# Second layer's attention: output products ahead of the scores within a step

### Which function is being tuned?

```python
scores = jnp.einsum('bqhd,bkd->bhqk', q_full, k_full) * sm_scale
scores = jnp.where(causal[None, None], scores, jnp.finfo(scores.dtype).min)
attn = jax.nn.softmax(scores, axis=-1)
o_ckv = jnp.einsum('bhqk,bkr->bqhr', attn, ckv)
```

### Which lines change?

Within a step the outputs of tile s - 3 (or of the head before) are issued ahead of the scores of tile s and of the row scores. Nothing else is touched; waits, buffers and counts stay.

```diff
                     for s in range(NC):
                         if s == 0:
                             pe.wait_ge(d["k_rest_done"], 2 * b + 2)
+                        if s >= LAG:
+                            outputs(h, s - LAG)
+                        elif behind:
+                            outputs(h - 1, s - LAG + NC)
                         scores(h, u, s)
                         if ahead:
                             for r in AHEAD.get(s, ()):
                                 row_scores(h + 1, r)
-                        if s >= LAG:
-                            outputs(h, s - LAG)
-                        elif behind:
-                            outputs(h - 1, s - LAG + NC)
                         if ahead and s == 10:
                             turn_shift(h + 1)
```

### What does the profiler show before the change?

How to read it: one execution, slowest core, us unless ns; L and a number is a source line. 1 busy time by engine, 2 the same in 40 slices (tenths; PEclk the granted TensorE clock), 3 DMA queues, 4 the chain that set the end, 5 groups by cost and what they waited for, 6 DMA issues and landing times. The chain is left out here.

```text
span 2638.8 us, 39493 instructions
## 1 busy us (share of the span) xinstructions
PE 2137.4 (81%) x10923; PEld 1380.1 (52%) x10988; DVE 1313.8 (50%) x2944; ACT 1157.1 (44%) x2316; POOL 698.6 (26%) x800
## 2 busy tenths in 40 slices
PE   5877889999871228899985468999988899997798
PEld 2542222323241114788865234777765477776587
DVE  5777778878127003344432566454424544542543
ACT  1663677767610001222221123777733477774222
POOL 1331000000011750000001662666630066663100
PEclk7785899999855557999997678999989899998899
DMA  7900000000101520677764320010110001012000
GB/s 216 260 1 1 1 0 0 0 0 0 36 1 38 177 74 8 200 224 224 224 182 130 87 77 25 24 31 25 25 27 0 1 23 29 23 30 76 0 17 16
DMA packets 186659, 167.16 MB, mean 63 GB/s; under 512 B 18787, under 2 KB 172949, under 8 KB 186326
## 3 DMA queue, kind: packets, MB, share of 16 engines
q1 hardware_dynamic: 175510, 139.42, 18.5%
q0 software_dynamic: 9696, 26.75, 3.1%
q10 hardware_dynamic: 1376, 0.02, 0.0%
HBM read 96.15 MB, written 61.60 MB: 60 GB/s over the span
## 5 line engine op out<-in xcount | busy, mean ns | idle before, releaser
L2404 POOL TENSOR_TENSOR w_rest<-work,w_head 128x512 fp32r<-128x512 f32 (+3 forms) x384 | 394.8, 1034 | 274.7 <-ACT w_head L2361 238.5
L725 DVE TENSOR_REDUCE half_max<-m_ps 128x1 f32<-128x512 f32 x512 | 319.8, 684 | 71.0 <-PE m_ps L645 69.5
L2266 DVE TENSOR_REDUCE piece_max<-m_ps 128x1 f32<-128x512 f32 (+3 forms) x384 | 202.8, 552 | 251.6 <-PE m_ps L2191 189.3
L782 ACT ACTIVATE weights<-s_ps 128x512 f32<-128x512 f32 x512 | 265.1, 605 | 71.0 <-PE s_ps L664 70.4
L2361 ACT ACTIVATE w_head<-work 128x512 fp32r<-128x512 f32 (+3 forms) x384 | 201.4, 525 | 105.2 <-PE o_ps L2227 98.6
L645 PE MATMUL m_ps<-kT,qT 96*128 (+1 forms) x512 | 211.8, 416 | 13.9 <-ACT weights L782 5.5
L664 PE MATMUL s_ps<-qT,kT 99*128 (+1 forms) x512 | 195.0, 391 | 20.9 <-ACT weights L782 20.6
L2357 ACT ACTIVATE work<-s_ps 128x512 f32<-128x512 f32 (+3 forms) x384 | 187.3, 488 | 51.8 <-PE s_ps L2215 24.6
L974 PE MATMUL ex_up_ps<-rowsT,ex_wgv 128*128 128x256 f32 (+1 forms) x768 | 179.0, 383 | 2.7 <-DMA ex_wo<-in_L_ffn_wo_dram 1.9
L2227 PE MATMUL o_ps<-w_head,lat_head 128*128 128x512 f32 (+3 forms) x384 | 172.8, 450 | 0.3 <-POOL w_rest L2404 0.3
L974 PEld LDWEIGHTS ex_up_ps<-rowsT,ex_wgv 128*128 128x128 f32 (+1 forms) x768 | 144.0, 188 | 26.3 <-DMA ex_wo<-in_L_ffn_wo_dram 2.3
(11 more groups left out here) (363 smaller groups left out, 4375.2 us busy)
## 6 DMA issues: line engine op xcount, KB each, us to landing
slots<-zero SPq DMA_DIRECT2D x8, 3456.0 KB, 27.5
rows<-slots SPq DMA_DIRECT2D x64, 256.0 KB, 2.9
slots<-ex_out SPq DMA_DIRECT2D x64, 256.0 KB, 2.1
ex_wgv<-in_L_ffn_wg_dram SPq DMA_DIRECT2D x76, 176.0 KB, 2.8
ex_wgv<-in_L_ffn_wv_dram SPq DMA_DIRECT2D x76, 176.0 KB, 3.3
ex_wo<-in_L_ffn_wo_dram SPq DMA_DIRECT2D x76, 128.0 KB, 3.1
oT<-work SPq DMA_DIRECT2D x64, 128.0 KB
w_down<-l_inverse SPq DMA_DIRECT2D x32, 256.0 KB, 3.8
```

Of the source, the lines that this page charges most:

```text
L725: dve.tensor_reduce(half_max[:, u // 16, u // 2 % 8, u % 2:u % 2 + 1], m_ps[:, BANK[u], :], AX.X, ALU.max).then_inc(max_done, 1)
L782: act.activation(w[:, s % 2 * 4 + j, :], s_ps[:, BANK[4 * s + j], :], ACT.Exp, scale=HD ** -0.5).then_inc(w_done, 1)
L2266: dve.tensor_reduce(piece_max[:, qt, k0 // 512:k0 // 512 + 1], m_ps[:, r % 2, 0:n], AX.X, ALU.max).then_inc(d["max_done"], 1)
L2404: pool.tensor_tensor(w_rest[:, s % 3, c0:512], w[:, s % 3, c0:512], w_head[:, s % 3, c0:512], ALU.subtract).then_inc(d["w_rest_done"], 1)
```

### How fast was the old version?

| quantity | value |
|---|---|
| median of 3 runs | 2631.74 us |
| the profiled execution's own time | 2640.77 us |
| its span | 2638.8 us |
| TensorE matmul busy, share of the span | 2137.4 us, 81% |
| VectorE, ScalarE, GpSimd busy | 1313.8, 1157.1, 698.6 us |
| mean granted TensorE clock | 0.868 |
| first and last output product (`o_ps`) of this stage | 1643.6 and 2409.0 us |

### What was predicted before the run?

TensorE was taken to set the time; 0 to 6 us (say 1) at head starts and 0.5 to 1 us at each of two call ends summed to plus 1 to 8, likeliest plus 2: 2634 us, 2628 to 2647 in 8 cases of 10.

### What happened to the run time?

Slower: a run takes 0.60% more time than it did.

After the change the kernel took 2653.78 us (median of 10 runs, 2646.71 to 2658.17); the kernel before, timed beside it, 2637.57 us (10 runs). The ratio is 1.0060, 95% interval 1.0045 to 1.0075: slower, by about 16 us. The profiled execution took 2650.17 us, its span is 2648.2 us.

A forecast was written before the change was run, and what follows sets the result against it.

The forecast's parts named there:

- What bounds the stage: Both attention calls: TensorE sets the time, busy 285 of 300 and 293 of 300 us; freeing ScalarE's 0.33 us wait buys nothing.
- That the change spends slack: Attention steps: outputs belong to a tile one step younger, so the lag falls from three steps to a little over two.
- The size of the slack: Tile 0 of each head: about 0.2 us left of about 1 us; 0 to 6 us lost over 32 heads, say 1.
- The end of a call: Last tile of each call: one product fewer covers its exponential, copy and subtraction, costing 0.5 to 1 us, twice.
- The way to the slower side: Three tiles of each head: GpSimd and ScalarE fall behind 0.3 us each, adding 29 us, so 2660 us.

### Why was the prediction wrong?

**What bounds the stage: right.** The prediction said that in the second layer's attention, the stage that was changed, TensorE sets the time and that ScalarE's waits on it are off the path. With the new order kept in all heads but the last of each call, and ScalarE's loop over pairs of heads written out as straight code, nothing was lost on TensorE any more. ScalarE's rounding copy then waited 4.4 us for the output products where it had waited 98.6 us, and the kernel took 0.9986 of the time before (0.9969 to 1.0002): no gain that is clear of noise.

**That the change spends slack: right.** It was read as a lag shortened from three steps to a little over two. From the last score matmul of a head's first tile to its output products TensorE has 3.00 us of work of its own, where it had 4.19.

**The size of the slack: this step failed.** The prediction worked out one head's start, from the exponential at 1812.80 us in the trace before, found about 0.2 us left, and held it for all 32 heads: "0 to 0.2 us in each of 32 heads, 0 to 6 us, say 1". That head was an odd one. In every even head made by ScalarE's loop over pairs a table load of 1.28 us stands ahead of the first exponential, and before the change it had already used up the slack that was taken to be about 1 us: the products started 0.06 us behind the remainder, as they were released. The sum lacked this term: 0.8 us in each of six heads of each of two calls, where "say 1" was put for all heads together. For odd heads the price was right, as they lose no time that their length shows (19.18 us after, 19.21 before), but the 0.2 us was not: the products start 0.06 us behind the remainder there too. The prediction put them where the product of the last tile stood, 3.16 us behind the last score matmul (1812.54 to 1815.70). The products ahead of that place are then 256 and 128 wide and no longer 384 and 256, and it comes at 3.00 us. That odd heads lose nothing is thus in part luck.

**The main cause of the measured outcome** is the reload of ScalarE's function table at the top of its loop, once in two heads, which the old order of TensorE just covered and the new one doesn't. With that loop written out as straight code, so that 14 loads became 2, the changed kernel took 0.9997 of the time before (0.9981 to 1.0013), against 1.0060 (1.0045 to 1.0075) with the loop, and 10.1 of the 12.6 us that the stage had lost came back. The same edit on the kernel before changed nothing that the times show (0.9994, 0.9980 to 1.0007).

The load takes 1283 ns in all 14 cases here. In the even head that was looked at, the copy ahead of it ends 0.02 us before it and the exponential starts 0.02 us after it, so it delays the engine by 1.3 us. The Trainium skill, page "ScalarE: Activation LUTs", section "What ACT_TABLE_LOAD costs", gives about 1283 ns for the load and about 1380 ns of drain beside it for a switch to a different set. The trace agrees on the first figure. The second doesn't show in this even head, where only exponentials and copies run before and after the load, so that no switch is needed.

With the loop there are seven loads in each call, one at the top of each pass, and with straight code one in each. The Trainium skill, page "ScalarE activation tables: per-element evaluation and per-set limits", section "Table sets in the compiler and the runtime", states that the compiler's back end places the table loads per block. The counts fit this if the body of a loop is a block of its own; no run here tests that separately.

**The end of a call: right that it costs, wrong in place and size.** The prediction took 0.5 to 1 us for the last tile of each call. From the last turn of the shift (the transposes that stand once in each head but the last) to the last output product, the end of a call took 21.90 us where it had taken 19.34, so 2.6 us in each call, and the wait of the last tile grew only from 0.16 to 0.27 us. What the prediction missed is that the last head has no row scores of a next head to fill the gaps, so that its tiles 0, 1 and 4 wait too, 0.67, 0.56 and 0.25 us. With the last head alone put back into the old order the end took 19.35 us again, and the kernel 1.0034 of the time before (1.0018 to 1.0051).

**The way to the slower side** named in the prediction, ScalarE and GpSimd falling behind by 0.3 us at three tiles of every head, and 2660 us, lay nearer to the measured time than the forecast, but by another road: it would have shown in odd heads as well, and those run at 19.18 us, no longer than the 19.21 of before.

**What stays open.** The medians differ by 16 us and the stage by 12.6; within the interval these agree, and no cause for the rest was looked for. In the profiled executions nothing outside the two calls is longer: 156.7 us before and 156.4 after between them, 229.8 and 229.7 behind the second. Nor is it known why a pair of heads with neither loads nor waits takes 38.33 us in the new order and 38.42 in the old one.

### What carries over to other kernels?

An order of work that shows no waits may have no slack: before taking lead time from a producer, look for the latest of its deliveries over a whole period of every engine's loop, not at one clean instance, and price the slack there. A loop boundary on a helper engine is such a place, as a table load may sit at its top. Where the work that fills the gaps ends early, as in the last pass of a software pipeline, the old lead may be needed even if the steady passes can do without.

### What did the runs show of the hardware that was not expected?

A function table that ScalarE already holds is loaded again at each pass of its loop, 1283 ns each time: in this stage 14 times with the loop and 2 times as straight code, though only exponentials and copies run there. While it is covered it costs next to nothing (without it the kernel before took 0.9994 of its time, 0.9980 to 1.0007); uncovered by 0.8 us it costs that in each pass.
